# First stage of a two-layer graph network: W0's product in three rounded parts, whole-row score products, 25 chunks

## The chip, the cores and the metric

The kernel runs on one core of a Trainium2 chip. The metric is the device time of one execution in microseconds, from three runs. The core's engines are TensorE (PE; its weight loads are shown as PEld), VectorE (DVE), ScalarE (ACT), GpSimd (POOL) and SyncE (SP, which here only issues transfers). Each engine works off its own queue in the order written; they meet at semaphores.

## The reference

N = 3125 nodes with 1024 features, E = 50000 edges (src, dst), two attention layers with a residual around each. What matters here is the first:

```
h = relu(layernorm(x))
xp = (h @ W0).reshape(N, 4, 256)
a_src[n, h] = sum_c xp[n, h, c] * att_src[h, c]
a_dst[n, h] = sum_c xp[n, h, c] * att_dst[h, c]
...
e = leaky_relu(a_src[src] + a_dst[dst], 0.2)      # edges and self loops
alpha = softmax of e over the edges of each dst
x = x + relu(segment_sum(xp[src] * alpha, dst) + bias)
```

The second layer multiplies by W1 and averages, for each source, over its destinations with weights exp(-leaky_relu(...)). All arithmetic is in 32-bit floats.

## The kernel before, in words

There are three stages, one after the other, with a barrier between them. `lists_and_project` (stage one) makes xp with its scores, writes it as rows of table0, and builds for each window of 32 nodes the lists of its edges by destination and by source. `attend` (stage two) gathers rows of table0 by the lists and makes the first layer's result; `collect` (stage three) does the same for the second layer. The change touches stage one alone.

Stage one has no planner: the order of every engine's queue is written out by hand, as a loop over 25 tiles of 128 nodes, and semaphores tie the queues together. A pass of the loop on one engine is called its loop i.

The projection. SP loads x of a tile (`load`, L381) two tiles ahead. ScalarE makes the mean, the variance and the root (`statistics`, L497, L500, L503), VectorE the reciprocal and the bias (`rescale`, L670, L672), ScalarE the normalised tile (`normalise`, L510). TensorE transposes it in two halves of four blocks (`transpose_h`, L586) into one PSUM bank `tp`, ScalarE copies each half out (`keep_transposed`, L517), and TensorE multiplies each half by W0 in full precision (`multiply`, L596). ScalarE copies the product into a row (`keep_xp`, L525).

The scores. VectorE multiplies and sums the row with att_src and att_dst, for each of four heads and each of the two in an instruction of its own (`score`, L682), GpSimd splits a_src into three 16-bit parts (`split_scores`, L464 to L468), and ScalarE issues the store of the row (`store_row`, L540).

The lists by source. The 392 columns of 128 edges are worked off in 28 chunks of 14 columns. `chunks_of(i)` says which chunks belong to loop i: some loops have two. For each chunk VectorE marks the windows of its edges (`mark_chunk`, L777), TensorE counts (`count_up`, L608), ScalarE keeps the counts (L532), VectorE places the edges (`spread_chunk`, L784 to L803), TensorE packs them (`pack_runs`, L618), VectorE keeps the run (`keep_run`, L810 to L818), and GpSimd scatters it to memory (`scatter`, L451). These steps of one chunk lie in successive loops.

The lists by destination. VectorE searches the edges' last windows, broadcast to `last_bc` (`first_rows`, L710 to L713), ahead of the loop; GpSimd pulls the edges with five indirect transfers (L475), ahead of its own loop; VectorE makes the lists of them in loop 6 (`list_by_dst`), and TensorE and ScalarE turn them in loop 7 (`turn_lists`, L628).

In loops 17 to 24 VectorE also multiplies W1 by the second layer's attention vectors (`score_w1`, L825); SP loads its parts `w_t` (L421) between the tiles of x, and waits there for an earlier `score_w1`:

```
for i in range(2, TILES):
    load(i)
    if VA_STEP <= i and i - VA_STEP < KC:
        k = i - VA_STEP
        if k >= 2:
            sp.wait_ge(va_scored, 2 * k - 2)
        sp.dma_start(w_t[k % 2][:, :], ...)
```

The last tile has 53 rows. In stage three the product with W1 is already made of three rounded parts (L1786 to L1788; W1 is rounded at L1733 and split at L1891, the left operand split at L1860).

Of the kernel before, what the change touches and what calls it, by code (L numbers as in the profile page):

```python
# [69 lines left out]
BLK = 392  # L70
# [3 lines left out]
CHUNKS = 28  # L74
# [106 lines left out]
def lists_and_project(nc, x, src, dst, w0, att_src, att_dst, w1, a1, pack_d, last_d, va_d, list_d,  # L181
# [11 lines left out]
    with ExitStack() as ctx:  # L193
# [8 lines left out]
        w_sb = sb("w0_sb", [P, KC, D])  # L202
# [3 lines left out]
        hT = [sb(f"hT{k}", [P, KC, P]) for k in range(2)]  # L206
# [8 lines left out]
        prod = sb("prod", [P, C])  # L215
        asd = [sb(f"asd{k}", [P, 2, H]) for k in range(2)]
        eps = sb("eps", [P, 1])

        d_i = sb("d_i", [EQ, LEN], I32)
        s_i = sb("s_i", [EQ, LEN], I32)  # L220
        pack = sb("pack", [EQ, LEN], I32)
        tail_pack = sb("tail_pack", [TAIL_ROWS // 2, 2 * PULL], I32)
        part_i = [sb(f"part_i{k}", [EQ, LEN], I32) for k in range(3)]
        last16 = sb("last16", [EQ, EJ, P // PULL], BF16)
        sw_f = sb("sw_f", [EQ, LEN])
        pay_f = sb("pay_f", [EQ, LEN])
        last_bc = sb("last_bc", [NWP, EPAD // PULL], BF16)
# [15 lines left out]
        pulled = sb("pulled", [NWP, CAP], I32)  # L243
        field = sb("field", [NWP, CAP], I32)
        near = sb("near", [NWP, CAP])
        inside = sb("inside", [NWP, CAP])
        valid = sb("valid", [NWP, CAP])
        idx_f = sb("idx_f", [NWP, CAP])
# [30 lines left out]
        w_t = [sb(f"w1_t{k}", [P, D]) for k in range(2)]  # L279
        a_bc = sb("a1_bc", [P, 2, D])  # L280
        w_prod = sb("w_prod", [P, D], BF16)
# [3 lines left out]
        tp = ctx.enter_context(nc.psum_tensor("tp", [P, HALF], F32))  # L285
        mm = [ctx.enter_context(nc.psum_tensor(f"mm{k}", [P, D], F32)) for k in range(2)]
        aux = [ctx.enter_context(nc.psum_tensor(f"aux{k}", [P, HALF], F32)) for k in range(2)]

        weights_in = sem("weights_in")
# [8 lines left out]
        h_used = sem("h_used")  # L298
        hT_done = sem("hT_done")
        mm_done = sem("mm_done")  # L300
# [71 lines left out]
        def _(sp):  # L372
# [19 lines left out]
            for c in range(KC):  # L392
                sp.dma_start(w_sb[:, c, :], w0[c * P:(c + 1) * P, :]).then_inc(weights_in, 16)
# [33 lines left out]
        def _(pool):  # L427
# [29 lines left out]
            def split_scores(i):  # L457
# [3 lines left out]
                pool.wait_ge(scored, 2 * H * (i + 1))  # L461
                if i >= 2:
                    pool.wait_ge(row_out[k], 16 * (i // 2))
                then(pool.tensor_copy(parts16[:, :, 0], asd[k][:, 0, :]), score_split)  # L464
                then(pool.tensor_tensor(rest[:, 0, :], asd[k][:, 0, :], parts16[:, :, 0], ALU.subtract), rest_done)
# [22 lines left out]
        def _(act):  # L488
# [45 lines left out]
            def store_row(i):  # L534
# [3 lines left out]
                act.wait_ge(scores_kept, 3 * i + 3)  # L538
# [7 lines left out]
            keep_transposed(0, 1)  # L546
            act.wait_ge(parts_turned, 2)
            act.activation(sw_T[:, :], aux[0][:, 0:BLK], ACT.Copy).then_inc(parts_kept, 1)
            act.activation(win_T[:, :], aux[0][:, 0:BLK], ACT.Copy).then_inc(parts_kept, 1)
            act.activation(pay_T[:, :], aux[1][:, 0:BLK], ACT.Copy).then_inc(parts_kept, 1)  # L550
            statistics(1)
            normalise(1)
            for i in range(TILES):
                if i + 1 < TILES:
                    keep_transposed(i + 1, 0)
                if i + 2 < TILES:
                    statistics(i + 2)
                if i + 1 < TILES:
                    keep_transposed(i + 1, 1)
                if i + 2 < TILES:  # L560
                    normalise(i + 2)
                if i >= 1:
                    store_row(i - 1)
                keep_xp(i)
                if i == LIST_STEP + 1:
                    act.wait_ge(list_turned, 2)
# [2699 lines left out]
```

## Time and profile before

| | us |
|---|---|
| median of three runs | 1829.14 |
| lowest, highest | 1826.33, 1829.35 |
| profiled execution | 1826.85 |
| its span | 1825.5 |
| PE, PEld busy in the span | 1511.7, 810.3 |
| DVE, POOL, ACT busy | 1153.3, 1008.9, 455.0 |

The shares of busy time are means over three stages with different limits; a stage is read from its own stretch. Rows of a timeline are instructions in order of their start in microseconds from the span's start, with their length; equal neighbours are merged (x16), and in square brackets stands how long the engine was idle ahead of them and what ended that. A full-precision matmul appears as two records.

### The profile page before, as it was taken

Reading aid. Unit: us, or ns where it says so; the run is one execution under the profiler, and the core shown is the slowest. Engines: PE = TensorE matmul, PEld = TensorE weight load, DVE = VectorE, ACT = ScalarE, POOL = GpSimd, SP = SyncE. Lnnn points to the kernel's source line nnn. Section 1 sums busy time; section 2 is a strip of 40 time slices with the busy share of each in tenths; the row PEclk is TensorE's granted clock in tenths of the full one; section 3 lists DMA queues with packets and bytes.
Section 4 is the critical chain, followed back from the end, with each engine's and each line's share of the span. In section 5 each row is a group of like instructions: output and inputs, shape, how many; then the busy total and the mean of one; then the engine's idle time right before and its main releaser. Section 6 shows DMA issues by size and latency. Waiting matters only on the chain. (4 is left out here: it accounts for less than half of the span.)

```text
span 1825.5 us, 29122 instructions
## 1 busy us (share of the span) xinstructions
PE 1511.7 (83%) x11057; PEld 810.3 (44%) x11057; DVE 1153.3 (63%) x2884; ACT 455.0 (25%) x796; POOL 1008.9 (55%) x1062
## 2 busy tenths in 40 slices
PE   4998999999177777688777778559999999999996
PEld 2454555544044444344444444214555445554554
DVE  3879688898457778677777777634444444444442
ACT  3333334331012212212221221222222222222221
POOL 1211111111577777777777773077777777777750
PEclk9998999999568888888889988779999999999998
DMA  7221212221699999999999997399999999999981
GB/s 232 66 73 49 73 49 97 84 85 66 241 409 403 404 407 399 397 396 405 398 402 396 393 408 264 111 410 407 408 405 397 408 403 405 396 390 408 405 351 60
DMA packets 167055, 546.01 MB, mean 299 GB/s; under 512 B 31433, under 2 KB 36416, under 8 KB 166552
## 3 DMA queue, kind: packets, MB, share of 16 engines
q0 software_dynamic: 128128, 418.07, 58.3%
q1 hardware_dynamic: 35180, 112.07, 16.4%
q10 hardware_dynamic: 3600, 13.93, 1.9%
q8 instruction: 90, 1.47, 0.3%
q14 instruction: 57, 0.47, 0.1%
HBM read 537.47 MB, written 54.88 MB: 324 GB/s over the span
## 5 line engine op out<-in xcount | busy, mean ns | idle before, releaser
L1111 POOL DMA_INDIRECT ring<-layer_rows,idx x360 | 393.0, 1092 | 141.6 <-issue 102.0
L1692 POOL DMA_INDIRECT ring<-layer_rows,idx x368 | 378.2, 1028 | 112.1 <-issue 111.8
L596 PE MATMUL mm<-w_sb,hT 128*128 128x512 f32 x800 | 354.8, 597 | 0.0
L1241 PE MATMUL acc<-ring,weight 128*32 128x256 f32 (+1 forms) x3600 | 301.7, 446 | 4.6 <-DVE weight L1383 4.6
L596 PEld LDWEIGHTS mm<-w_sb,hT 128*128 128x128 f32 x800 | 149.9, 192 | 169.9 <-issue 169.9
L1754 PE MATMUL acc<-ring,weight 128*32 128x512 f32 x1568 | 199.0, 614 | 27.6 <-ACT weight L1702 27.3
L1241 PEld LDWEIGHTS acc<-ring,weight 128*32 128x32 f32 (+1 forms) x3600 | 144.1, 129 | 112.2 <-issue 61.4
L464 POOL CAST row_l<-asd 128x4 bf16<-128x4 f32 x25 | 4.8, 191 | 322.8 <-DVE asd L682 322.8
L1348 DVE TENSOR_REDUCE highest<-wide 128x4 f32<-128x512 f32 x125 | 85.1, 681 | 148.5 <-PE wide L1195 147.6
L1836 DVE TENSOR_TENSOR weight<-neg_al,ring 128x128 f32<-128x128 f32 x100 | 29.2, 292 | 227.4 <-DMA ring<-layer_rows,idx 204.8
L1786 PE MATMUL mm_l<-w_high,hT_high 128*128 128x512 f32 x400 | 166.3, 416 | 1.8 <-DVE y L1868 1.8
L1787 PE MATMUL mm_l<-w_low,hT_high 128*128 128x512 f32 x400 | 159.5, 399 | 0.0
L1788 PE MATMUL mm_l<-w_high,hT_low 128*128 128x512 f32 x400 | 159.4, 398 | 0.0
L1702 ACT ACTIVATE weight<-weight 128x128 f32<-128x128 f32 x125 | 38.7, 310 | 443.7 <-DVE weight L1841 443.7
L1121 ACT ACTIVATE score_T<-turned 128x128 bf16<-128x128 f32 (+1 forms) x125 | 34.2, 274 | 343.7 <-PE turned L1177 338.7
L682 DVE CUSTOM_DVE_ANT_0 prod<-row_l,att_bc 128x256 f32<-128x256 f32 x200 | 84.9, 424 | 42.6 <-issue 30.5
L1786 PEld LDWEIGHTS mm_l<-w_high,hT_high 128*128 128x128 f32 x400 | 75.9, 190 | 56.5 <-issue 38.4
L1754 PEld LDWEIGHTS acc<-ring,weight 128*32 128x32 f32 x1568 | 43.9, 111 | 125.4 <-issue 125.4
L1177 PE MATMUL turned<-ident,ring 128*12 128x128 bf16 x450 | 31.1, 236 | 77.5 <-DMA ring<-layer_rows,idx 65.6
L1788 PEld LDWEIGHTS mm_l<-w_high,hT_low 128*128 128x128 f32 x400 | 76.0, 190 | 18.4
L1787 PEld LDWEIGHTS mm_l<-w_low,hT_high 128*128 128x128 f32 x400 | 76.3, 191 | 15.4
L1383 DVE TENSOR_TENSOR weight<-e,onehot 128x512 f32<-128x512 f32 x125 | 77.4, 682 | 0.4 <-ACT e L1132 0.4
(285 smaller groups left out, 2260.1 us busy)
## 6 DMA issues: line engine op xcount, KB each, us to landing
layer_rows<-row_l ACTq DMA_DIRECT2D x25, 544.0 KB
layer_rows<-row_l SPq DMA_DIRECT2D x25, 544.0 KB, 6.7
x<-xb SPq DMA_DIRECT2D x25, 512.0 KB
x1t<-x SPq DMA_DIRECT2D x25, 512.0 KB, 8.8
xt<-in_x_dram SPq DMA_DIRECT2D x24, 512.0 KB, 3.7
xb<-in_x_dram SPq DMA_DIRECT2D x24, 512.0 KB, 11.3
own<-layer_rows SPq DMA_DIRECT2D x24, 512.0 KB
out_dram<-y SPq DMA_DIRECT2D x24, 512.0 KB
```

The lines of the kernel that those rows point to most:

```text
L596: last = pe.matmul(mm[k][:, f * HALF:(f + 1) * HALF], hT[k][:, c, :], w_sb[:, c, f * HALF:(f + 1) * HALF], start=c == 0, stop=c == KC - 1)
L682: dve.tensor_tensor_reduce(out=prod[:, :], in0=row[k][:, h * C:(h + 1) * C], in1=att_bc[:, j, h * C:(h + 1) * C], scale=1.0, scalar=0.0, o ...
L1111: pool.indirect_dma_start(out=ring[:, t % 2, blocks(c), :][:, q, :], out_offset=None, in_=lines_of(table0), in_offset=bass.IndirectOffsetO ...
L1241: last = pe.matmul(acc[t % 2][k * n:(k + 1) * n, h, :], by[:, k, h, :], ring[:, t % 2, blocks(c), h * C:(h + 1) * C][:, k, :], start=c == ...
L1348: then(dve.tensor_reduce(highest[:, c, :], wide[r % 2][:, :, :], AX_X, ALU.max), maxed)
L1383: dve.tensor_tensor(weight[:, c, :].rearrange("p (q h n) -> p q h n", q=q, h=H), e[:, blocks(c), :].rearrange("p q (h o) -> p q h o", o=1) ...
L1692: pool.indirect_dma_start(out=fetched(t, c)[:, q, :], out_offset=None, in_=lines_of(table1), in_offset=bass.IndirectOffsetOnAxis(ap=idx, a ...
L1702: act.activation(weight[t % 2][:, c, :], weight[t % 2][:, c, :], ACT.Exp).then_inc(weighed, 1)
L1754: last = pe.matmul(acc[t % 2][q * wide:(q + 1) * wide, f * HALF:(f + 1) * HALF], weight[t % 2][:, c, q * wide:(q + 1) * wide], fetched(t, ...
L1786: pe.matmul(mm[:, cols], hT_high[:, c, :], w_high[:, c, cols], start=c == 0, stop=False)
L1787: pe.matmul(mm[:, cols], hT_high[:, c, :], w_low[:, c, cols], start=False, stop=False)
L1788: last = pe.matmul(mm[:, cols], hT_low[:, c, :], w_high[:, c, cols], start=False, stop=c == KC - 1)
```

## The change

W0 arrives in `w_landing`; ScalarE rounds it to `w_high` (`round_w`) and VectorE subtracts (`split_w`) to give `w_low`, in the landing's own memory. The transposed tile is treated likewise (`hT_high`, `hT_low`, `keep_low`), with one PSUM bank for each half. The product is high x high + high x low + low x high, in rounded 32-bit floats. The scores are two VectorE products over whole rows (`multiply_scores`), of which ScalarE sums each head (`add_up`) and copies a_src into the row (`keep_scores`). There are 25 chunks of 16 columns, 400 in all: two ahead of loop 0, and one in each of loops 0 to 22. `first_rows` moves to the end of VectorE's loop 1; the lists by destination are made in four pieces, in loops 6 to 9, and turned one at a time in loops 9 and 10. Parts of the memory are shared, so `a_bc` is loaded later. `store_row(i - 1)` moves behind `keep_xp(i)`. VectorE's loop has a new order.

```diff
-BLK = 392
+BLK = 400
 EJ = 4
 EQ = BLK // EJ
 EPAD = BLK * P
-CHUNKS = 28
+CHUNKS = 25
...
-        w_sb = sb("w0_sb", [P, KC, D])
+        w_high = sb("w0_high", [P, KC, D], F32R)
+        with nc.sbuf_tensor("w0_landing", [P, KC, D], F32) as w_landing:
+            pass
...
         ht = [sb(f"ht{k}", [P, D]) for k in range(2)]
-        hT = [sb(f"hT{k}", [P, KC, P]) for k in range(2)]
+        hT_high = [sb(f"hT_high{k}", [P, KC, P], F32R) for k in range(2)]
...
-            sp.dma_start(a_bc[:, :, :].rearrange("p k n -> p (k n)"), a1.to_broadcast([P, 2 * D])).then_inc(a1_in, 16)
             for i in range(2, TILES):
                 load(i)
+                if i == VA_STEP - 2:
+                    sp.wait_ge(list_turned, 2)
+                    sp.dma_start(a_bc[:, :, :].rearrange("p k n -> p (k n)"), a1.to_broadcast([P, 2 * D])).then_inc(a1_in, 16)
                 if VA_STEP <= i and i - VA_STEP < KC:
...
-                act.activation(hT[i % 2][:, k * half:(k + 1) * half, :].rearrange("p k n -> p (k n)"), tp[:, :], ACT.Copy)\
-                    .then_inc(hT_done, 1)
+                act.activation(hT_high[i % 2][:, k * half:(k + 1) * half, :].rearrange("p k n -> p (k n)"), tp[k][:, :],
+                               ACT.Copy).then_inc(hT_done, 1)
+
+            def round_w(c):
+                act.wait_ge(w0_in[c], 16)
+                act.activation(w_high[:, c, :], w_landing[:, c, :], ACT.Copy).then_inc(rounded, 1)
+
+            def add_up(i, j):
+                act.wait_ge(multiplied, 2 * i + j + 1)
+                for h in range(H):
+                    part = products[j][:, h * C:(h + 1) * C]
+                    act.activation(part, part, ACT.Copy, accum_out=(a_src, a_dst)[j][:, i, h:h + 1]).then_inc(scored, 1)
+
+            def keep_scores(i):
+                act.wait_ge(scored, 2 * H * i + H)
+                if i >= 2:
+                    act.wait_ge(row_out[i % 2], 16 * (i // 2))
+                act.activation(row[i % 2][:, D:D + H], a_src[:, i, :], ACT.Copy).then_inc(scores_kept, 1)
 
             def keep_xp(i):
...
                     keep_transposed(i + 1, 0)
                 if i + 2 < TILES:
                     statistics(i + 2)
+                if i >= 1:
+                    add_up(i - 1, 0)
                 if i + 1 < TILES:
                     keep_transposed(i + 1, 1)
+                if i >= 1:
+                    keep_scores(i - 1)
                 if i + 2 < TILES:
                     normalise(i + 2)
                 if i >= 1:
+                    add_up(i - 1, 1)
+                keep_xp(i)
+                if i >= 1:
                     store_row(i - 1)
-                keep_xp(i)
-                if i == LIST_STEP + 1:
-                    act.wait_ge(list_turned, 2)
+                if i == LIST_STEP + 3:
+                    act.wait_ge(list_turned, 1)
                     act.activation(idx0[:, :, :].rearrange("p c w -> p (c w)"), aux[0][:, 0:RC * NWP], ACT.Copy)\
                         .then_inc(list_kept, 1)
-                    act.activation(loc0[:, :, :].rearrange("p c w -> p (c w)"), aux[1][:, 0:RC * NWP], ACT.Copy)\
+                if i == LIST_STEP + 4:
+                    act.wait_ge(list_turned, 2)
+                    act.activation(loc0[:, :, :].rearrange("p c w -> p (c w)"), aux[0][:, 0:RC * NWP], ACT.Copy)\
                         .then_inc(list_kept, 1)
                 for c in chunks_of(i - 1):
                     keep_counts(c)
+            add_up(TILES - 1, 0)
+            keep_scores(TILES - 1)
+            add_up(TILES - 1, 1)
...
                     c = k * half + n
-                    last = pe.transpose(tp[:, n * P:(n + 1) * P], ht[i % 2][:, c * P:(c + 1) * P], ident[:, :])
+                    last = pe.transpose(tp[k][:, n * P:(n + 1) * P], ht[i % 2][:, c * P:(c + 1) * P], ident[:, :])
                 last.then_inc(h_used, 1)
 
             def multiply(i, part):
                 k = i % 2
-                pe.wait_ge(hT_done, 2 * i + part + 1)
+                pe.wait_ge(low_done, 2 * i + part + 1)
                 if i >= 2:
                     pe.wait_ge(xp_copied, i - 1)
                 for c in range(part * half, (part + 1) * half):
+                    if i == 0:
+                        pe.wait_ge(split, c + 1)
                     for f in range(2):
-                        last = pe.matmul(mm[k][:, f * HALF:(f + 1) * HALF], hT[k][:, c, :],
-                                         w_sb[:, c, f * HALF:(f + 1) * HALF], start=c == 0, stop=c == KC - 1)
+                        cols = slice(f * HALF, (f + 1) * HALF)
+                        pe.matmul(mm[k][:, cols], hT_high[k][:, c, :], w_high[:, c, cols], start=c == 0, stop=False)
+                        pe.matmul(mm[k][:, cols], hT_high[k][:, c, :], w_low[:, c, cols], start=False, stop=False)
+                        last = pe.matmul(mm[k][:, cols], hT_low[k][:, c, :], w_high[:, c, cols], start=False,
+                                         stop=c == KC - 1)
                 if part == 1:
                     last.then_inc(mm_done, 1)
...
             for i in range(TILES):
                 if i + 1 < TILES:
                     transpose_h(i + 1, 0)
-                multiply(i, 0)
+                if i >= 1:
+                    multiply(i, 0)
                 if i + 1 < TILES:
                     transpose_h(i + 1, 1)
                 multiply(i, 1)
-                if i == LIST_STEP + 1:
-                    turn_lists(1 + max(c for n in range(-1, i - 1) for c in chunks_of(n)),
-                               1 + max(c for n in range(-1, i - 2) for c in chunks_of(n)))
+                if i == LIST_STEP + 3:
+                    turn_list(0, idx_f, idx_f[:, OWN * P:CAP], chunks_of(i - 1)[0])
+                if i == LIST_STEP + 4:
+                    turn_list(1, near, from_back[:, :], chunks_of(i - 1)[0])
...
-            def score(i):
-                k = i % 2
+            def multiply_scores(i, j):
                 dve.wait_ge(xp_copied, i + 1)
-                if i >= 2:
-                    dve.wait_ge(score_split, PARTS * (i - 1))
-                for h in range(H):
-                    for j in range(2):
-                        dve.tensor_tensor_reduce(out=prod[:, :], in0=row[k][:, h * C:(h + 1) * C],
-                                                 in1=att_bc[:, j, h * C:(h + 1) * C], scale=1.0, scalar=0.0,
-                                                 op0=ALU.mult, op1=ALU.add, accum_out=asd[k][:, j, h:h + 1])\
-                            .then_inc(scored, 1)
-                        dve.wait_ge(scored, i * (2 * H) + 2 * h + j + 1)
-                dve.tensor_copy(a_src[:, i, :], asd[k][:, 0, :]).then_inc(scores_kept, 1)
-                dve.tensor_copy(a_dst[:, i, :], asd[k][:, 1, :]).then_inc(scores_kept, 1)
-                if i >= 2:
-                    dve.wait_ge(row_out[k], 16 * (i // 2))
-                dve.tensor_copy(row[k][:, D:D + H], asd[k][:, 0, :]).then_inc(scores_kept, 1)
+                if i >= 1:
+                    dve.wait_ge(scored, 2 * H * (i - 1) + H * (j + 1))
+                dve.tensor_tensor(products[j][:, :], row[i % 2][:, 0:D], att_bc[:, j, :], ALU.mult)\
+                    .then_inc(multiplied, 1)
+
+            def split_w(c):
+                dve.wait_ge(rounded, c + 1)
+                dve.tensor_tensor(w_low[:, c, :], w_landing[:, c, :], w_high[:, c, :].bitcast(F32), ALU.subtract)\
+                    .then_inc(split, 1)
+
+            def keep_low(i, k):
+                dve.wait_ge(hT_done, 2 * i + k + 1)
+                cols = slice(k * half, (k + 1) * half)
+                dve.tensor_tensor(hT_low[i % 2][:, cols, :].rearrange("p k n -> p (k n)"), tp[k][:, :],
+                                  hT_high[i % 2][:, cols, :].rearrange("p k n -> p (k n)").bitcast(F32), ALU.subtract)\
+                    .then_inc(low_done, 1)
 
...
             for c in chunks_of(-1):
                 mark_chunk(c)
-            dve.wait_ge(weights_in, 16 * (KC + 2))
+            dve.wait_ge(weights_in, 32)
             for i in range(TILES):
                 for c in chunks_of(i - 3):
                     keep_run(c)
+                if i >= 1:
+                    multiply_scores(i - 1, 0)
+                    multiply_scores(i - 1, 1)
+                if i + 1 < TILES:
+                    keep_low(i + 1, 0)
+                if i + 2 < TILES:
+                    rescale(i + 2)
                 for c in chunks_of(i - 2):
                     spread_chunk(c)
-                if i + 2 < TILES:
-                    rescale(i + 2)
+                if i + 1 < TILES:
+                    keep_low(i + 1, 1)
                 for c in chunks_of(i):
                     mark_chunk(c)
+                if i == 1:
+                    first_rows()
                 if i == LIST_STEP:
+                    take_targets()
+                if i == LIST_STEP + 1:
+                    find_valid()
+                if i == LIST_STEP + 2:
                     list_by_dst()
+                if i == LIST_STEP + 3:
+                    place_by_dst()
                 if VA_STEP <= i and i - VA_STEP < KC:
                     score_w1(i - VA_STEP)
-                score(i)
+            for j in range(2):
+                multiply_scores(TILES - 1, j)
             for c in chunks_of(TILES - 3):
                 keep_run(c)
```

## Rows read from the trace of the kernel before

**Rows 1.** busy time by stretch: us, busy us (count) of each engine, PEclk, DMA share, GB/s
```profile
200.00:250.00 50.00, 50.00 (x213) 25.37 (x212) 40.49 (x113) 18.53 (x30) 8.44 (x19) 1.00 0.20 67
```

**Rows 2.** timeline of ScalarE, product copies: start us, us, engine line, operation, [idle before <-releaser]
```profile
100.68 1.02 ACT L525 ACTIVATE row_l<-mm 128x1024 f32<-128x1024 f32 x1 [2.06 <-PE mm L596]
...
225.42 1.02 ACT L525 ACTIVATE row_l<-mm 128x1024 f32<-128x1024 f32 x1 [2.06 <-PE mm L596]
...
241.34 1.02 ACT L525 ACTIVATE row_l<-mm 128x1024 f32<-128x1024 f32 x1 [2.06 <-PE mm L596]
...
324.12 1.02 ACT L525 ACTIVATE row_l<-mm 128x1024 f32<-128x1024 f32 x1 [2.05 <-PE mm L596]
```

**Rows 3.** timeline of TensorE in stage one, half a regular loop and the counting
```profile
249.75 0.60 PE L586 MATMUL tp<-ident,ht 128*128 128x128 f32 x4
...
250.18 7.03 PE L596 MATMUL mm<-w_sb,hT 128*128 128x512 f32 x16
...
257.05 1.43 PE L608 MATMUL aux<-of_window,before 128*128 128x100 f16 x28
...
258.32 0.81 PE L618 MATMUL aux<-parts,of_window 128*100 128x98 f16 x14
```

**Rows 4.** timeline of TensorE in stage three, rounded matmuls and a weight load
```profile
1601.32 0.39 PE L1787 MATMUL mm_l<-w_low,hT_high 128*128 128x512 f32 x1
1601.32 0.19 PEld L1788 LDWEIGHTS mm_l<-w_high,hT_low 128*128 128x128 f32 x1
...
1605.06 0.39 PE L1788 MATMUL mm_l<-w_high,hT_low 128*128 128x512 f32 x1
```

**Rows 5.** timeline of VectorE in stage one, where a run, spreading and marking start
```profile
246.45 0.21 DVE L810 SCALAR_TENSOR_TENSOR starts<-bases,sign,region 100x1 uint32<-100x1 f32 x1
...
247.31 0.35 DVE L784 TENSOR_TENSOR rank_terms<-win_T 128x196 f16<-128x196 f16 x1
...
253.84 1.61 DVE L777 TENSOR_TENSOR of_window<-win_T,windows 128x1400 f16<-128x1400 f16 x1
```

**Rows 6.** groups by line, stage one: xcount | busy us, mean ns | idle before
```profile
L682 DVE CUSTOM_DVE_ANT_0 prod<-row_l,att_bc 128x256 f32<-128x256 f32 x200 | 84.9, 424 | 42.6 <-issue 30.5 <-ACT row_l L525 4.2 <-DVE of_window L777 1.6
...
L497 ACT ACTIVATE unread<-xt 128x1024 bf16<-128x1024 f32 x25 | 26.3, 1053 | 44.3 <-DMA xt<-in_x_dram 44.3
...
L497 ACT ACTIVATION_READ_ACCUMULATOR unread<-xt 128x1 f32 x25 | 4.8, 193 | 0.0
```

**Rows 7.** groups and one line in later stages (the line: min/median/max ns)
```profile
L1702 ACT ACTIVATE weight<-weight 128x128 f32<-128x128 f32 x102 | 31.6, 310 | 359.9 <-DVE weight L1841 359.9
...
L1860 DVE TENSOR_TENSOR hT_low<-tp_l,hT_high 128x512 fp32r<-128x512 f32 x44 | 30.4, 691 | 51.1 <-ACT hT_high L1714 51.1
...
L1891 DVE TENSOR_TENSOR w_low<-below,w_high x3: 1225/1225/1225, 1200.9 to 1231.8; 128x1024 fp32r<-128x1024 f32 x3
```

**Rows 8.** timeline of the start of stage one
```profile
35.73 6.75 DVE L710 TENSOR_SCALAR_CACHE_REDUCE last_bc<-last_bc,wid 100x6272 bf16<-100x6272 bf16 x1 [11.64 <-DMA last_bc<-row_last_windows]
...
39.37 1.06 ACT L497 ACTIVATE unread<-xt 128x1024 bf16<-128x1024 f32 x1 [12.03 <-DMA xt<-in_x_dram]
...
42.79 0.17 DVE L713 CAST pull_idx<-pull_f 100x5 uint32<-100x5 f32 x1
...
50.27 1.61 POOL L475 DMA_INDIRECT pulled<-edge_pack,pull_idx  x1 [0.30 <-issue]
```

**Rows 9.** timeline of VectorE, ScalarE and SP late in stage one
```profile
341.19 1.22 DVE L825 CUSTOM_DVE_ANT_0 w_prod<-w_t,a_bc 128x1024 bf16<-128x1024 f32 x1
...
347.16 1.06 ACT L497 ACTIVATE unread<-xt 128x1024 bf16<-128x1024 f32 x1 [4.79 <-DMA xt<-in_x_dram]
...
411.70 0.33 SPq L421 DMA_DIRECT2D w_t<-in_L_gnn_W_dram  x1
...
424.07 1.06 ACT L497 ACTIVATE unread<-xt 128x1024 bf16<-128x1024 f32 x1 [12.26 <-DMA xt<-in_x_dram]
```

**Rows 10.** timeline at the end of stage one: the store of the last row
```profile
465.24 0.33 ACTq L540 DMA_DIRECT2D layer_rows<-row_l  x1
```

More of the change, by code:

```diff
@@ L205, in lists_and_project @@
         ht = [sb(f"ht{k}", [P, D]) for k in range(2)]
-        hT = [sb(f"hT{k}", [P, KC, P]) for k in range(2)]
+        hT_high = [sb(f"hT_high{k}", [P, KC, P], F32R) for k in range(2)]
+        hT_low = [sb(f"hT_low{k}", [P, KC, P], F32R) for k in range(2)]
         row = [sb(f"row_l0_{k}", [P, PITCH]) for k in range(2)]
@@ L214, in lists_and_project, with lent @@
         nbias = [sb(f"nbias_l0_{k}", [P, 1]) for k in range(2)]
-        prod = sb("prod", [P, C])
-        asd = [sb(f"asd{k}", [P, 2, H]) for k in range(2)]
         eps = sb("eps", [P, 1])
-        d_i = sb("d_i", [EQ, LEN], I32)
-        s_i = sb("s_i", [EQ, LEN], I32)
-        pack = sb("pack", [EQ, LEN], I32)
+        shared = sb("shared", [P, 8 * LEN])
+        def lent(part, size, n, dt=F32):
+            return shared[0:part, n * size:(n + 1) * size].bitcast(dt)
+        d_i = lent(EQ, LEN, 0, I32)
+        s_i = lent(EQ, LEN, 1, I32)
+        pack = lent(EQ, LEN, 2, I32)
         tail_pack = sb("tail_pack", [TAIL_ROWS // 2, 2 * PULL], I32)
-        part_i = [sb(f"part_i{k}", [EQ, LEN], I32) for k in range(3)]
+        part_i = [lent(EQ, LEN, 3 + k, I32) for k in range(3)]
         last16 = sb("last16", [EQ, EJ, P // PULL], BF16)
-        sw_f = sb("sw_f", [EQ, LEN])
-        pay_f = sb("pay_f", [EQ, LEN])
-        last_bc = sb("last_bc", [NWP, EPAD // PULL], BF16)
+        sw_f = lent(EQ, LEN, 6)
+        pay_f = lent(EQ, LEN, 7)
+        lent_first = sb("lent_first", [P, EPAD // PULL // 2])
+        last_bc = lent_first[0:NWP, :].bitcast(BF16)
+        pulled = lent_first[0:NWP, D:D + CAP].bitcast(I32)
+        products = [sb(f"products{k}", [P, D]) for k in range(2)]
         before = sb("before", [P, P], F16)
@@ L242, in lists_and_project @@
         pull_idx = sb("pull_idx", [NWP, 1 + RUNS], U32)
[L243 to L248, printed above, removed]
+        field = lent(NWP, CAP, 1, I32)
+        near = lent(NWP, CAP, 2)
+        inside = lent(NWP, CAP, 3)
+        valid = lent(NWP, CAP, 4)
+        idx_f = lent(NWP, CAP, 5)
         junk = sb("junk", [NWP, CAP], BF16)
@@ L298, in lists_and_project @@
         h_used = sem("h_used")
+        rounded = sem("w0_rounded")
+        split = sem("w0_split")
         hT_done = sem("hT_done")
+        low_done = sem("low_done")
+        multiplied = sem("multiplied")
         mm_done = sem("mm_done")
@@ L546, in _ @@
             keep_transposed(0, 1)
+            for c in range(half):
+                round_w(c)
             act.wait_ge(parts_turned, 2)
@@ L550, in _ @@
             act.activation(pay_T[:, :], aux[1][:, 0:BLK], ACT.Copy).then_inc(parts_kept, 1)
+            for c in range(half, KC):
+                round_w(c)
             statistics(1)
@@ L620, in pack_runs, with turn_list @@
                 last.then_inc(packed_done, 1)
[L622 to L623 removed]
+            def turn_list(n, lists, shared, tables):
+                pe.wait_ge(list_ready, (1, 3)[n])
                 pe.wait_ge(counts_kept, tables)
[L625 to L631 removed]
+                for c in range(RC):
+                    last = pe.transpose(aux[0][:, c * NWP:(c + 1) * NWP], lists[:, c * P:(c + 1) * P] if c < OWN else shared,
+                                        ident[0:NWP, 0:NWP])
+                last.then_inc(list_turned, 1)
+                pe.wait_ge(list_kept, n + 1)
             pe.wait_ge(ident_set, 1)
@@ L859, in _ @@
             split_edges()
+            keep_low(0, 0)
+            for c in range(half):
+                split_w(c)
+            keep_low(0, 1)
+            for c in range(half, KC):
+                split_w(c)
             rescale(1)
-            first_rows()
             fields()
```

41 lines of the change are left out of this document (19 added, 22 removed).

## Prediction

> **What bounds the kernel now.** I read the view by stretches first. The first stage (projection and lists) takes some 473 us; from there the second and third stages run, which this change does not touch, so only the end of stage one counts. In its middle the reader sees PE busy 50.00 of 50 us at full clock, VectorE 40.49, ScalarE 18.53 [rows 1]. Then the timeline of ScalarE: its copy of tile i's product closes one "loop" of the in-order queues. A regular loop takes 241.34 - 225.42 = 15.9 us; from tile 3 to tile 16 thirteen loops take 223.4, 17.2 each, since two chunks in one loop and the list work lengthen some [rows 2]. The timeline of TensorE explains 15.9: two groups of four transposes (0.43 to the next matmul), two halves of sixteen full-precision passes (257.05 - 250.18 = 6.87 each), and 14 counting and 14 packing matmuls (28 in 258.32 - 257.05 = 1.27): 0.86 + 13.74 + 1.27 = 15.9 [rows 3]. So regular loops are TensorE's; VectorE, about a fifth less busy, sets the longer ones.
>
> **TensorE in a regular loop.** Out go 32 passes (13.74). In come 48 rounded matmuls. In stage three the same three-part form starts one every (1605.06 - 1601.32)/16 = 0.234 us [rows 4]; 48 x 0.234 = 11.2, and I add 0.16 for the slower first start of each half: 11.5. Chunks hold 16 blocks for 14, always one per loop: 32 x 0.0455 = 1.46. With 0.86 + some 0.1 of changeover the loop is 14.0, 1.9 less.
> In rows 4 the weight load of 0.19 us starts together with the matmul before its own and hides behind it. The Trainium skill, "TensorE: Matmul & The Clock Gate", section "Part 3: Packing small matmuls — row/col tiling", says, apart from a background weight buffer, that a weight load overlaps running matmuls only where the row groups differ. All loads here use all rows, so by that rule alone they would stand in line; the trace of stage three disagrees, with 0.234 from start to start.
>
> **VectorE in a regular loop.** Out go eight products at 0.424 and the reading of their sums [rows 6], and three small copies. In come two whole-row products, priced as the 128x1024 subtraction of stage three, 1.225 [rows 7]: 2.5 with gaps; and two subtractions hT_low at 0.691 [rows 7]: 1.45. Stays: the end of a run 0.86 (246.45 to 247.31), spreading plus rescale 6.53 (247.31 to 253.84), marking 1.61 [rows 5]. Spreading and marking grow with the chunk by at least nothing and at most 16/14 (6.53 to 7.46, 1.61 to 1.84); part of each instruction is fixed, so I take 7.25 and 1.84. Sum: 0.86 + 2.5 + 1.45 + 7.25 + 1.84 = 13.9 (13.0 to 14.2 by the bounds). VectorE and TensorE are now equal, at 14.0 a loop.
>
> **ScalarE.** Eight copies of 128x256 with a sum come in. One costs between 0.31 (128x128) [rows 7] and 1.05 (128x1024) [rows 6]; between them in proportion 0.42, plus 0.193 for reading the sum, less overlap: 0.53, so 4.2 a loop. With two transposes kept (1.2), statistics (2.75: two passes of rows 6 and the root), normalising, keeping the product and the counts it comes to some 11.5, below 14. It is off the path where it doesn't wait.
>
> **The start: one long wait is added.** W0 is rounded by ScalarE (8 x 1.05) and split by VectorE (8 x 1.25); in the old trace both engines mostly wait then, since x of tile 2 came at 39.4 and the search over last_bc ran from 35.7 to 42.5 [rows 8]. a_bc (1 MB) leaves the queue ahead of x of tile 2, which I put at 37. By the queues' order: VectorE splits edges to 18.1, splits W0 to 29.5, rescales tile 1, prepares fields and marks two chunks to 36.4, rescales tile 2 at 40, marks the third and enters loop 1 at 43. Loop 1: products 2.5, hT_low 0.7, rescale, two chunks spread (14.0) to 61.0, hT_low and marking to 63.6, and only then first_rows, 7.1, to 70.8. GpSimd's five pulls come next: in the old trace from 42.96 to 51.88, 8.9 [rows 8]; then it splits the scores of tile 0 (1.5): 81.2. But ScalarE, in order, stands at the store of row 0 (which needs that split) from 55.8 on. Behind it wait its counts copy (PE's next counting), its transposes (VectorE's hT_low of tile 3) and the statistics. From 81.2: hT_low 83, statistics 85, spreading 92.3, packing 93.5. So TensorE enters loop 3 at 93.5; in the old trace it did at 100.7 - 14.8 = 85.9 [rows 2] (0.86 + 13.74 of rows 3, and 0.2 until the copy starts). Loss 7.6. Without this wait it would be near 78; if the pulls take longer, every us is lost one to one.
>
> **Loops 3 to 16.** Regular: 14 x 14.0. The list work, 7.5 us of VectorE, is cut into loops 6 to 9 (2.2, 2.55, 1.95, 0.8), and TensorE waits twice, in loops 9 and 10, for ScalarE's copy of a list (about 2.2 each). Followed through both queues, TensorE enters loop 11 at 214.0 (regular alone: 205.5) and loop 17 at 297.8. Old: the copy of tile 16 at 324.12, less 0.2, and 1.27 + 0.4 of counting, packing and changeover: 325.6 [rows 2, 3]. Ahead by 27.8 here.
>
> **Loops 17 to 24: most is given back.** score_w1 adds 2.53 to VectorE in each (as before, where TensorE's 15.9 hid it): 16.4. Moreover SP loads x of tile i+2 only after score_w1 of the loop before. That work ends at 342.46 in the old trace and the x it lets go is used at 347.16: 4.7 later [rows 9] (4.6 to 5.4 for the next three). Before, VectorE rescaled after score and spreading, over 10 us later, so only tile 24 hurt. Now the rescale stands ahead of spreading: VectorE reaches it 4.1 into the loop, the statistics are ready at 4.85 + 2.75 = 7.6, it waits 3.6, and spreading waits behind it. Loops 18 to 21 become 20.1 each. For loop 22 the x of tile 24 (53 rows) came 424.07 - 411.70 = 12.4 after its issue [rows 9]; the loop is 27.6.
> The Trainium skill, "DMA: Bandwidth & Descriptors", section "Why a DMA increments its semaphore by 16 and not by 1", says that a transfer runs on the largest number of engines, up to 16, that divides its outer size: 53 rows would use a single one. That agrees with the 12.4, so it should recur; if it were a chance delay and the tile came in 4.85, the end would be 7.5 earlier, 1810.
> So VectorE enters loop 17 at 298.0, 18 at 314.4, 22 at 394.8, 23 at 422.4, 24 (no marking, no rescale in 23) at 436.7, and ends score_w1 of loop 24 at 449.6 (0.86 + 2.5 + 6.98 + 2.53). Then a product (1.25), ScalarE's four sums, the copy, four sums (4.5) and va_rows: the last row is stored at 455.8. Old: 465.24 [rows 10]. What follows the store stays.
>
> **Sum.** -7.6 at the start, +35.4 in loops 3 to 16, -18.4 in the rest: 9.4 earlier. The profiled execution took 1826.85 (span 1825.5), so 1817.5; the median of the three runs shown is 2.3 above it, so I say 1818.
>
> **Rivals.**
> (a) About no change: the start costs 6 to 12 us more, where pulls, half-clock TensorE after its long wait and W0's split add up. For it: every step there is in line behind the next. Against: the pulls have rows. 1824 to 1830.
> (b) Slower: a hand-over in every loop, ScalarE's statistics to VectorE's rescale, now ahead of spreading. In my schedule the root is ready 4.0 into the loop, VectorE wants it at 4.1: no slack. If it comes later by d, loops 3 to 16 grow by 14 d. The gain is gone at d = 0.67, and d = 1.0 gives 1832. For it: those two queues are full to within 0.1. Against: statistics need only x and one transposed half.
> (c) The late loads hide after all: four loops win 3.6 and loop 22 11: 1793. Against it is the order of the queues; for it only that the old trace shows one such stall of 4.2 us.
> (d) The three parts don't do what they say, since weight loads stand in line: 0.19 + 0.234 = 0.42 x 48 = 20.4 and loops of 22.8, some 22 x 6.9 more, 1970. That is what the rule on row groups would give here; rows 4 deny it.
>
> **How the numbers follow.** Forecast 0.58 with its own range 1808 to 1823; (a) 0.19; (b) 0.14; (c) 0.08; (d) 0.01. Range 1804 to 1833: it holds the forecast, (a) and most of (b). About 0.2% (3.7 us) can be told from no change: faster 0.58 + 0.08 = 0.66, same 0.19, slower 0.15.
>
> **What would show it.** Right: 0.234 between starts of the rounded matmuls in stage one; 14.0 between ScalarE's product copies in loops 11 to 16; a gap of 20 to 28 us in them between tiles 1 and 2, with the store behind GpSimd's pulls; VectorE idle before the rescale, 3.6 in loops 18 to 21 and near 11 in loop 22. Wrong: regular loops of 15 or more, no such idle time, or a stage two that changes its length.

## The result and the profile after

The changed kernel takes 1804.76 us (median of four runs, 1802.46 to 1807.17) against 1829.2 before: ratio 0.9863, 95% interval 0.9848 to 0.9877. It is 24.4 us faster, where 11 were forecast: the side was right, the time lies just inside the range of 1804 to 1833, and the gain is more than twice the forecast one.

The profiled execution took 1807.17 (span 1805.5). In it the last row of stage one is stored at 442.79, where it was 465.24 [rows 10]: 22.4 earlier. Forecast was 455.8, 9.4 earlier. Here is ScalarE's timeline of the changed kernel, product copies of tiles 3, 4, 15, 16, 17, 18, 21 and 22, and the last store (columns as in rows 2; L557 answers to L525):

```profile
104.44 1.02 ACT L557 ACTIVATE row_l<-mm 128x1024 f32<-128x1024 f32 x1 [2.07 <-PE mm L649]
117.79 1.02 ACT L557 ACTIVATE row_l<-mm 128x1024 f32<-128x1024 f32 x1 [2.07 <-PE mm L649]
...
273.46 1.02 ACT L557 ACTIVATE row_l<-mm 128x1024 f32<-128x1024 f32 x1 [2.07 <-PE mm L649]
286.81 1.02 ACT L557 ACTIVATE row_l<-mm 128x1024 f32<-128x1024 f32 x1 [2.07 <-PE mm L649]
300.16 1.03 ACT L557 ACTIVATE row_l<-mm 128x1024 f32<-128x1024 f32 x1 [2.07 <-PE mm L649]
317.46 1.00 ACT L557 ACTIVATE row_l<-mm 128x1024 f32<-128x1024 f32 x1
...
376.73 1.00 ACT L557 ACTIVATE row_l<-mm 128x1024 f32<-128x1024 f32 x1
404.28 1.00 ACT L557 ACTIVATE row_l<-mm 128x1024 f32<-128x1024 f32 x1
...
442.79 0.33 ACTq L572 DMA_DIRECT2D layer_rows<-row_l  x1
```

A regular loop is now 13.35 us (117.79 - 104.44, 286.81 - 273.46), not the 15.9 of before [rows 2] and not the 14.0 of the forecast. From tile 18 to 21 three loops take 59.3, 19.8 each, and the next takes 27.55: the late part is slower than before, as forecast.

The stretches tell who is full. First a row of regular loops, then loops 18 to 21, then loop 22 (columns as in rows 1):

```profile
246.77:286.81 40.04, 40.04 (x269) 33.48 (x267) 38.59 (x64) 28.08 (x82) 8.11 (x18) 1.00 0.27 90
300.16:376.73 76.57, 59.66 (x368) 49.83 (x365) 59.67 (x98) 36.95 (x108) 9.59 (x24) 0.89 0.24 88
376.73:404.28 27.55, 15.95 (x88) 13.27 (x88) 15.52 (x26) 9.22 (x30) 2.48 (x7) 0.76 0.14 48
```

In the regular loops TensorE is busy all 40.04 and VectorE 38.59 of its 40; in rows 1 VectorE had a fifth to spare. In the late loops neither is full: TensorE stands idle for 16.9 of 76.57 and 11.6 of 27.55, and its granted clock, 1.00 (2.4 GHz) in the regular loops, falls to means of 0.89 and 0.76.

### The profile page after: what moved, and what is told of

It is laid out like the page before. It is cut to its first block and busy times, and to the rows that moved or that the text cites. A ratio compares the mean times of both kernels' runs of the same rounds, so it can differ in the third digit from the quotient of the medians.

```text
span 1805.5 us, 30036 instructions
## 1 busy us (share of the span) xinstructions
PE 1461.8 (81%) x11473; PEld 895.5 (50%) x11473; DVE 1157.3 (64%) x2472; ACT 542.6 (30%) x1226; POOL 1010.4 (56%) x1059
## 3 DMA queue, kind: packets, MB, share of 16 engines
q10 hardware_dynamic: 3600, 13.93, 1.9%
## 5 line engine op out<-in xcount | busy, mean ns | idle before, releaser
L647 PE MATMUL mm<-w_high,hT_high 128*128 128x512 f32 x400 | 166.4, 416 | 0.2 <-DVE w_low L737 0.2
L480 POOL CAST row_l<-a_src 128x4 bf16<-128x4 f32 x25 | 10.3, 412 | 275.6 <-ACT products L544 275.6
L648 PE MATMUL mm<-w_low,hT_high 128*128 128x512 f32 x400 | 160.2, 401 | 0.0
L649 PE MATMUL mm<-w_high,hT_low 128*128 128x512 f32 x400 | 160.0, 400 | 0.0
L649 PEld LDWEIGHTS mm<-w_high,hT_low 128*128 128x128 f32 x400 | 77.8, 195 | 17.7
L647 PEld LDWEIGHTS mm<-w_high,hT_high 128*128 128x128 f32 x400 | 78.8, 197 | 15.6 <-issue 0.5
L648 PEld LDWEIGHTS mm<-w_low,hT_high 128*128 128x128 f32 x400 | 78.5, 196 | 15.2
```

What stands on the lines that cost most here:

```text
L647: pe.matmul(mm[k][:, cols], hT_high[k][:, c, :], w_high[:, c, cols], start=c == 0, stop=False)
L648: pe.matmul(mm[k][:, cols], hT_high[k][:, c, :], w_low[:, c, cols], start=False, stop=False)
L649: last = pe.matmul(mm[k][:, cols], hT_low[k][:, c, :], w_high[:, c, cols], start=False, stop=c == KC - 1)
```

## The experiments

All edits are to the changed kernel, and ratios are to the kernel before. The diffs are shortened: `...` marks what is left out, and a comment in them can stand for code. Each experiment from "What fills the regular loop" on was run once. Beside four of them the kernel before took 1834.51, some 5 more than elsewhere, so these are read by the length of their loops and by the store of the last row of stage one (442.79 in the changed kernel), not by their total.

**Late loads.** SyncE loads each waiting part of W1 one tile of x later.

```diff
-                if VA_STEP <= i and i - VA_STEP < KC:
-                    k = i - VA_STEP
-                    if k >= 2:
-                        sp.wait_ge(va_scored, 2 * k - 2)
-                    sp.dma_start(w_t[k % 2][:, :], ...)
+                if i in (VA_STEP, VA_STEP + 1):
+                    load_w1(i - VA_STEP)      # the same wait and load
+                if i >= VA_STEP + 3:
+                    load_w1(i - VA_STEP - 1)
+            load_w1(KC - 1)
```

> SyncE's order alone is changed: each part of W1 that waits for score_w1 is loaded one tile of x later, so no x waits for score_w1. Theory (the late loops are long because x of tile i+2 comes after score_w1 of the loop before, and the rescale that needs it stands ahead of VectorE's spreading): VectorE's waits before the rescale in loops 18 to 22, 26.3 us in the changed kernel, go; loops 18 to 21 fall from 19.8 to 16.0 and loop 22 from 27.6 to 16.0, so about 26 us less than the changed kernel: near 1778. Rival (the late loops are long because VectorE and TensorE hand over badly, and another wait steps in): at most 8 us less, 1797 or more.

Measured: 1778.98 (ratio 0.9723, 0.9709 to 0.9738), 25.8 under the changed kernel. These are the waits of the changed kernel in the late loops that the edit removes or shortens, and under them SyncE's wait for `score_w1` (who waited for whom: us in total, times, longest):

```profile
ACT unread L513 <- DMA xt<-in_x_dram: 41.5, 5, 14.4
PEld aux L671 <- DVE parts L863: 33.5, 6, 11.8
PE aux L671 <- DVE parts L863: 32.3, 6, 11.6
DVE rstd_l L723 <- ACT std_l L519: 26.3, 5, 11.5
```

```profile
SPq L437 <- DVE va L885: 137.6, 6, 35.0
```

The chain: SyncE's load of W1 waits (last line) and holds up the x behind it, x comes late to ScalarE (first line), its root late to VectorE's rescale (`rstd_l`), and spreading, which follows, late to TensorE's packing (`aux`). In the experiment the two lines of x and of the rescale are not among the waits, TensorE's for spreading fall from 32.3 to 12.0, and the copies of tiles 18 to 22 stand at

```profile
311.58 1.02 ACT L562 ACTIVATE row_l<-mm 128x1024 f32<-128x1024 f32 x1 [1.24 <-PE mm L654]
327.05 1.02 ACT L562 ACTIVATE row_l<-mm 128x1024 f32<-128x1024 f32 x1 [0.72 <-PE mm L654]
344.65 1.02 ACT L562 ACTIVATE row_l<-mm 128x1024 f32<-128x1024 f32 x1 [2.07 <-PE mm L654]
359.03 1.02 ACT L562 ACTIVATE row_l<-mm 128x1024 f32<-128x1024 f32 x1 [0.73 <-PE mm L654]
374.99 1.02 ACT L562 ACTIVATE row_l<-mm 128x1024 f32<-128x1024 f32 x1 [0.70 <-PE mm L654]
```

that is 63.4 for four loops, 15.9 each (16.0 expected), where the changed kernel took 86.8 (404.28 - 317.46). The theory holds; the rival's other wait did not step in.

**The last tile of x in two transfers.**

```diff
-                sp.dma_start(xt[k][0:size, :], rows(x, i, size)).then_inc(x_in[k], 16)
+                # last tile only: 48 rows, then 5, and a wait for both
+                sp.dma_start(xt[k][0:48, :], rows(x, i, 48)).then_inc(x_in[k], 16)
+                sp.dma_start(xt[k][48:TAIL, :], x[bass.ds(i * P + 48, TAIL - 48), :]).then_inc(x_in[k], 16)
```

> x of the last tile, 53 rows, comes in two transfers of 48 and 5 rows. Theory (53 rows go through one DMA engine and land 12.4 us after the issue): ScalarE's wait for that tile falls from 14.4 to near 7 us, loop 22 from 27.6 to 20, total near 1797. Rival (the late arrival is congestion or chance): no change, 1803 to 1807.

Measured: 1797.19 (0.9839, 0.9819 to 0.9858), 7.6 less than the changed kernel; one of the five runs (1804.25) lies among those of the changed kernel, but the last row is stored 7.7 earlier in the trace (435.09). ScalarE's timeline of this experiment, the statistics of tiles 23 and 24, and under it the same two of the changed kernel:

```profile
369.15 1.06 ACT L516 ACTIVATE unread<-xt 128x1024 bf16<-128x1024 f32 x1 [6.82 <-DMA xt<-in_x_dram]
...
389.04 1.06 ACT L516 ACTIVATE unread<-xt 128x1024 bf16<-128x1024 f32 x1 [6.70 <-DMA xt<-in_x_dram]
```

```profile
369.17 1.06 ACT L513 ACTIVATE unread<-xt 128x1024 bf16<-128x1024 f32 x1 [6.57 <-DMA xt<-in_x_dram]
...
396.73 1.06 ACT L513 ACTIVATE unread<-xt 128x1024 bf16<-128x1024 f32 x1 [14.37 <-DMA xt<-in_x_dram]
```

The wait for the 53 rows falls from 14.37 to 6.70 and is then that of any other tile: 128 rows come sooner than 53 in one transfer. Loop 22 falls from 27.55 to 19.9 (20 expected). In the changed kernel all transfers together move only 20 to 33 GB/s while the 53 rows come, from 388 to 396 (a view of 375 to 400 in 40 equal slices):

```profile
GB/s 0 0 418 411 94 0 0 0 0 0 0 0 0 0 0 0 157 315 374 7 0 20 26 26 26 26 26 26 26 26 26 33 26 20 0 0 0 0 0 0
```

The Trainium skill, "DMA: Bandwidth & Descriptors", section "Why a DMA increments its semaphore by 16 and not by 1", has the number of engines go by the divisors of the outer size; 48 rows can use 16, 53 one. The waits and the 26 GB/s agree.

**The start.** GpSimd splits the scores of tiles 0 and 1 ahead of its pulls.

```diff
+            split_scores(0)
+            split_scores(1)
             pool.wait_ge(empty_out, 32)
             pool.wait_ge(pull_ready, 1)
...
-            for i in range(TILES):
+            for i in range(2, TILES):
```

> GpSimd splits the scores of tiles 0 and 1 ahead of its five pulls instead of behind them; nothing else moves. Theory (at the start ScalarE stands 24.6 us at the store of row 0, and VectorE and TensorE stand behind it): row 0 is stored before 60 instead of 78, TensorE enters loop 3 some 11 us earlier, total near 1794. Rival (VectorE's first_rows and its two chunks hold the start anyway): under 3 us, 1802 or more.

Measured: 1802.87 (0.986, 0.9843 to 0.9876), 1.9 less (11 expected), with runs from 1799.3 to 1804.5 that overlap those of the changed kernel: by the total no verdict. The traces are clearer. In the changed kernel GpSimd waits for first_rows, and ScalarE, at the store of row 0, for GpSimd (the wait is shown at the next instruction, the counts):

```profile
POOL lent_first L491 <- DVE pull_idx L767: 65.5, 1, 65.5
ACT counts L564 <- POOL row_l L484: 24.6, 1, 24.6
```

In the experiment row 0 is stored at 51.75 instead of 78.22, and the copies of tiles 3 and 4 stand here:

```profile
95.39 1.02 ACT L559 ACTIVATE row_l<-mm 128x1024 f32<-128x1024 f32 x1 [1.77 <-PE mm L651]
...
110.33 1.02 ACT L559 ACTIVATE row_l<-mm 128x1024 f32<-128x1024 f32 x1 [2.06 <-PE mm L651]
```

So 9.1 us are won at tile 3 and 7.5 are left at tile 4; the last row is stored 7.0 earlier (435.84). A new wait stands in this stretch:

```profile
DVE run L879 <- DMA src_lists<-run,starts: 4.4, 1, 4.4
```

The first scatters now queue behind the pulls on GpSimd, and keep_run waits for one. The wait of 24.6 was real, but with it gone only 9.1 come free: the rest lay beside work of VectorE (first_rows, two chunks), which the experiment leaves where it is. From 40 to 80 VectorE is now busy 38.57 of the 40 us (columns as in rows 1; the changed kernel under it):

```profile
40.00:80.00 40.00, 28.72 (x178) 23.94 (x177) 38.57 (x56) 19.14 (x57) 7.42 (x13) 0.86 0.22 73
```

```profile
40.00:80.00 40.00, 30.29 (x198) 25.39 (x195) 32.00 (x43) 11.99 (x33) 6.73 (x10) 0.88 0.13 44
```

**The three together.**

> The three edits together: W1's waiting parts loaded behind x, scores of tiles 0 and 1 split ahead of the pulls, the last x in two transfers. Theory: the first two add up (26 + 11), the third gives nothing more since the x then comes a loop early: near 1767. Rival (stage two's gathers are bound by memory and take back what stage one gives, or the edits share one gain): 1778 or more.

Measured: 1775.05 (0.9712, 0.9694 to 0.973): 3.9 under the late loads alone, not 12; the runs of the two (1773.2 to 1780.3 and 1775.3 to 1779.8) overlap. In the traces the last row is stored at 409.87, 4.3 earlier than with the late loads alone (414.16), which is less than the 7.0 that the start gives by itself: the loop of tile 4 is 17.4 there. The third edit has nothing left to win, since with the late loads alone ScalarE no longer waits for any x in the late loops.

**The pulls behind GpSimd's loop 3**, and the late loads.

```diff
             for i in range(TILES):
                 for c in chunks_of(i - 3):
                     scatter(c)
                 split_scores(i)
+                if i == 3:
+                    # the wait for pull_ready and the five pulls, from ahead of the loop
```

> The loads of W1 behind x as in the first experiment, and GpSimd's five pulls behind its loop 3 (they were needed by VectorE's loop 6 only), so that neither ScalarE's first stores nor the first scatters stand behind them. Theory (moving the splits ahead won 11 us at the start, of which some 4.4 went again to VectorE's keep_run waiting for a scatter queued behind the pulls): that wait goes, the last row is stored some 4 us before the 409.9 of the three edits together, total near 1771. Rival (VectorE's own work at the start, first_rows and two chunks, is the bound there): no gain over the three edits, 1774 to 1776.

Measured: 1771.64 (0.9692, 0.967 to 0.9715), the fastest of all, 3.1% under the kernel before. The last row is stored at 406.57, 3.3 before the three together, and keep_run's wait is gone: tile 4's loop is 13.35 again (94.89 to 108.24). The last two runs were made in different sets, and their runs overlap (1773.2 to 1780.3 and 1769.1 to 1775.7); the 3.3 in the trace is what tells them apart.

**What fills the regular loop.** First TensorE loses a third of its product:

```diff
-                        pe.matmul(mm[k][:, cols], hT_high[k][:, c, :], w_low[:, c, cols], start=False, stop=False)
```

> TensorE leaves out the second of the three parts (high x low), 16 matmuls or 3.7 us a loop; all other queues keep their work. Theory (VectorE's own work is 13.4 us in a regular loop, so TensorE's 13.35 and VectorE's 13.4 are level): the regular loop stays at 13.4 to 13.5. Rival (TensorE alone sets the loop, VectorE has room): about 10 to 11 us a loop.

Measured: the regular loop is 13.45 (53.79 for four), the time 1807.83. In that stretch VectorE is busy 51.68 and TensorE 46.05, and the last row is stored 1.9 earlier (440.85):

```profile
241.13:294.92 53.79, 46.05 (x293) 38.11 (x291) 51.68 (x85) 37.44 (x109) 12.13 (x25) 0.87 0.25 91
```

A third of the matmuls gone wins nothing in the regular loop: VectorE's own loop is 13.45. Then VectorE loses a product:

```diff
-                dve.tensor_tensor(products[j][:, :], row[i % 2][:, 0:D], att_bc[:, j, :], ALU.mult)
+                # for j = 1, from tile 2 on: one column
+                dve.tensor_tensor(products[j][:, 0:1], row[i % 2][:, 0:1], att_bc[:, j, 0:1], ALU.mult)
```

> VectorE's whole-row product with att_dst shrinks to one column from tile 2 on (a_dst is then the sum of old products); ScalarE still sums. VectorE has 1.1 us less a loop. Theory (level engines): the regular loop stays at 13.35, since TensorE's 13.35 is full; only loops where VectorE alone sets the pace (8, 17 to 24) get about 1.1 shorter each, total 7 to 10 us below the changed kernel. Rival (VectorE sets the regular loop): it falls to 12.3.

Measured: the regular loop stays at 13.35 (241.69, 255.04, 268.39), the last row is stored 7.9 earlier (434.88), the time is 1798.35. TensorE is busy all the while:

```profile
228.35:281.73 53.38, 53.38 (x356) 44.62 (x354) 47.95 (x85) 37.43 (x108) 9.86 (x24) 1.00 0.27 93
```

So the two engines are level, within 0.1 us.

**The parts of the change.** First the product in one full-precision matmul of the rounded operands:

```diff
-                        # the three rounded parts
+                        last = pe.matmul(mm[k][:, cols], hT_high[k][:, c, :].bitcast(F32), w_high[:, c, cols].bitcast(F32),
+                                         start=c == 0, stop=c == KC - 1)
```

> One full-precision product of the two rounded operands in place of the three rounded parts; every other queue, the rounding and splitting too, as in the changed kernel. Theory: TensorE needs 0.8 + 13.74 + 1.48 = 15.9 a loop, regular loops 15.9 to 16.0, the late loops stay; about 2.5 x 10 = 20 to 25 us above the changed kernel. Rival (the gain is from the scores and the chunks, which took VectorE out of the way): regular loops under 14.5.

Measured: regular loops of 16.1, the last row at 478.40, 35.6 later, the time 1842.97 where the kernel before took 1834.51 beside it. Then the scores by eight summed products on VectorE, as before, without ScalarE's sums:

```diff
+                for h in range(H):
+                    dve.tensor_tensor_reduce(out=products[j][:, h * C:(h + 1) * C], ...
+                                             accum_out=(a_src, a_dst)[j][:, i, h:h + 1]).then_inc(scored, 1)
```

> The scores go back to eight summed products on VectorE a tile, ScalarE's sums leave; the rounded product, chunks and list pieces stay. Theory: VectorE has 4.0 - 2.3 = 1.6 us more a loop and alone sets 15.0 us in regular loops, 21.4 in loops 18 to 21; about 30 us above the changed kernel, which eats the gain of the whole change. Rival (VectorE has room): regular loops stay at 13.4.

Measured: regular loops of 13.93 (tiles 12 to 17: 235.56 to 305.23 in five), the last row at 450.31, 7.5 later, the time 1817.6. Neither expectation came: the loop does grow, but the old form costs VectorE 0.5 us more a loop and not 1.6. The trace of VectorE shows why:

```profile
267.78 0.42 DVE L728 CUSTOM_DVE_ANT_0 products<-row_l,att_bc 128x256 f32<-128x256 f32 x1
268.12 0.08 DVE L728 DVE_READ_ACCUMULATOR2_ANT a_src<- 128x1 f32 x1
268.12 0.42 DVE L728 CUSTOM_DVE_ANT_0 products<-row_l,att_bc 128x256 f32<-128x256 f32 x1
...
270.54 0.69 DVE L741 TENSOR_TENSOR hT_low<-tp,hT_high 128x512 fp32r<-128x512 f32 x1
```

Eight of them take 270.54 - 267.78 = 2.76, 0.345 apart, where two whole-row products take 2.27. In the kernel before, VectorE waited after each for its own sum, and they stood 0.465 apart. So the 8 x 0.12 = 0.96 between the two spacings is more than the 0.49 that the move to ScalarE saves. That the waits make up all of the 0.12 was not tried by itself: this experiment also writes each product to a place of its own.

So the rounded product carries the change: without it stage one is 35.6 longer, more than the whole gain of 22.4. Without the new scores it is 7.5 longer. The two are not to be added, since each was left out with the other in place. The start and the late loops cost 4.9 and 14.7 of it again. What the 25 chunks, the pieces of the lists and VectorE's new order give was not tried one by one.

**A size left over.**

```diff
                 load(i)
+                if 12 <= i < 18:
+                    sp.dma_start(spare[(i - 12) * N:(i - 12) * N + 1024, :], x[0:1024, :]).then_inc(spare_out, 16)
```

> The changed kernel with six copies of 4 MB from memory to memory added on SyncE's queue, in loops 10 to 17 or so; nothing else moves. Question: rounded matmuls start every 0.234 us in stage three, where transfers move 402 GB/s, and every 0.2285 us in stage one, at 93 GB/s. Theory (memory traffic slows the operands' reading): with the copies the matmuls of these loops start every 0.233 or 0.234 and the loop grows from 13.35 to 13.6. Rival (it is the stage's order or addresses, not the traffic): 0.2285 and 13.35 stay. Tiles of x may also come late behind the copies; only loops without that wait are read.

Measured: 1809.57. Three of the loops with copies take 15.0 to 16.1, since ScalarE waits there for the stores of earlier rows, 16.9 in all. But in stretches with 320 to 399 GB/s the rounded matmuls still start 0.228 apart on average (257 gaps), as in the changed kernel (177 gaps), whose stage three has 0.234. So copies from memory to memory, at that rate, don't stretch the spacing. Whether transfers that land in the core's own memory do was not tried.

## Why the prediction came out as it did

The forecast stood on three differences; here is each as the trace has it, from the first transposes of loops 3 and 17 and the last store. The kernel before enters loop 3 at 85.85 and loop 17 at 325.21, the changed one at 90.72 and 288.09.

| | forecast | measured | off by |
|---|---|---|---|
| start, to loop 3 | -7.6 | -4.9 | 2.7 |
| loops 3 to 16 | +35.4 | +42.0 | 6.6 |
| loops 17 to 24 and the end | -18.4 | -14.7 | 3.7 |
| stage one | +9.4 | +22.4 | 13.0 |

The total has a slip besides: 1817.5 for the profiled execution and 2.3 for the median make 1819.8, and not 1818. By its own working the forecast gain was 9.4 and not 11.

**The step that failed** is the size of the regular loop: "the loop is 14.0" for TensorE, and 13.9 for VectorE. They measured 13.35 and 13.45. The mechanism was right, but the terms of both sums were too long. TensorE's timeline of one loop of the changed kernel:

```profile
248.05 0.62 PE L634 MATMUL tp<-ident,ht 128*128 128x128 f32 x4
248.43 0.48 PE L647 MATMUL mm<-w_high,hT_high 128*128 128x512 f32 x1
248.74 0.39 PE L648 MATMUL mm<-w_low,hT_high 128*128 128x512 f32 x1
...
253.99 0.60 PE L634 MATMUL tp<-ident,ht 128*128 128x128 f32 x4
...
259.92 0.90 PE L661 MATMUL aux<-of_window,before 128*128 128x100 f16 x16
260.65 0.91 PE L671 MATMUL aux<-parts,of_window 128*100 128x98 f16 x16
261.40 0.62 PE L634 MATMUL tp<-ident,ht 128*128 128x128 f32 x4
```

Transposes to the first matmul take 0.38 (0.43 in rows 3), a half of 24 matmuls 5.56 (253.99 - 248.43; forecast 5.75), counting and packing 1.48 as forecast, and there is no changeover to add. The sum is 13.36, and the loop is 13.35. Of the 0.65 too much, some 0.4 is in the matmuls: I carried 0.234 over from stage three [rows 4], where stage one has 0.228, and added 0.16 a half for a slow first start, which costs 0.08 (0.31 to the second matmul); the rest is the transposes and the changeover. Over the nine regular loops among 3 to 16 that is 5.9 of the 6.6.

**VectorE** was sized 13.9 (its bounds add up to 12.95 and 14.11, and not to 13.0 and 14.2) and takes 13.45 from mark to mark:

```profile
246.79 1.81 DVE L837 TENSOR_TENSOR of_window<-win_T,windows 128x1600 f16<-128x1600 f16 x1
248.64 0.22 DVE L870 SCALAR_TENSOR_TENSOR starts<-bases,sign,region 100x1 uint32<-100x1 f32 x1
...
249.52 2.35 DVE L732 TENSOR_TENSOR products<-row_l,att_bc 128x1024 f32<-128x1024 f32 x2
...
251.79 0.68 DVE L743 TENSOR_TENSOR hT_low<-tp,hT_high 128x512 fp32r<-128x512 f32 x1
...
260.24 1.81 DVE L837 TENSOR_TENSOR of_window<-win_T,windows 128x1600 f16<-128x1600 f16 x1
```

Spreading was right. The products take 2.27 for 2.5 and hT_low 0.60 for 0.72 from start to start: I took full lengths plus a gap, but the next instruction starts before the one ahead has ended. VectorE's loop is 0.1 longer than TensorE's and doesn't set the pace here: it starts 1.87 behind ScalarE's copy of tile 13 (248.64 - 246.77) and 2.18 behind that of tile 16, and nothing waits for it yet. That both engines end level, which the forecast said, was right, and the two leave-out experiments show it; by these sizes, had only one of the two sums been too long, the loop would have stayed near 14.

**The late loops** were right in mechanism and nearly in size: the wait ahead of the rescale is 3.7 (3.6 forecast), loops 18 to 21 take 19.8 (20.1), loop 22 27.55 (27.6). The 3.7 us too much are lengths again: by VectorE's marks 0.3 in each loop from 18 to 21, 0.7 in loops 17 and 23, and some 1.9 from loop 24 to the last store, where ScalarE's sums stand 0.40 apart and not 0.53. **The start** was right too, the store of row 0 at 78.2 (81.2): VectorE's first_rows ended at 68.9 (70.8), and the pulls went in 7.9 from it (8.9). The copies of tiles 1 and 2 stand 33.8 apart there, 20.5 more than a regular loop; the 20 to 28 that were named as a sign fit this excess and the wait of 24.6, and not the distance.

Of the rivals, (a) and (b) did not come. Of (a) the slow TensorE did: from the store of row 0 to TensorE's loop 3 its granted clock was 0.50 (1.2 GHz), with waits of 5.0 and 8.8 in these 12.5 us, and still the start cost 4.9. In (b) the hand-over ScalarE to VectorE has no wait in regular loops, where the root ends 0.45 before VectorE's rescale (251.94 and 252.39); where VectorE lost a product, it waited 0.87 there. So there was slack, 0.45 where the forecast had 0.1, but little. (c) did not come by itself, but the first experiment made it so, and the 25 us that it was priced at are the 25.8 that were measured. (d) is denied in stage one also, with 0.228 between starts. Its 1970 was mixed: it adds 22 loops of 6.9, the difference to the loops before, to the forecast and not to 1829.

The later stages give nothing back: from stage two's first instruction to the end they take 1352.3 in the profile before, 1355.7 in the changed one, 1351.8 with the late loads and 1353.8 in the fastest kernel. The profiled runs differ by 19.7 and the medians by 24.4; a scatter of a few us in these stages, as between the four profiles, would account for that, but no run separates it.

## What to carry to other kernels

Where two engines are level, a sum of lengths and gaps on each makes both too long, and the error does not cancel: take durations from start to start, in runs of the same stage, and count a changeover once. When an order of a queue is rewritten, look for what a load waits for: here a load behind a wait for unrelated work cost as much as the change won. A wait after every instruction that sums into a cell may cost more than moving the summing to another engine saves (0.96 against 0.49 a loop here, the first by spacing alone).

## What the runs showed of the hardware

The 53 rows of the last tile landed later than 128 rows, at 20 to 33 GB/s; 48 and 5 did not (14.37 against 6.70 of waiting). VectorE's summed products of 256 columns start 0.345 apart when nothing waits between them, less than their shown length of 0.42. Rounded matmuls start 0.228 apart in stage one and 0.234 in stage three, and 320 to 399 GB/s of copies between memories made no difference.
